# Order of an attention stage's last output work against the next stage's first blocks

## What was changed

At each of the three passages TensorE's order was: decay products, blocks 0 to 3, the projection of chunk 2, the transposes of chunk 3, blocks 4 and 5. It becomes: decay products, the projection of chunk 2, block 0, the transposes of chunk 3, block 1, blocks 2 to 5. ScalarE's `og_high` of chunk 3 stood behind `raw_out` of block 3; it now stands ahead of `raw_out` of block 0. VectorE's `residual` of chunk 2 and `og_part` of chunk 3 stood behind the convolutions of blocks 2 and 3; they now stand ahead of those of blocks 0 and 1. In ScalarE's `local` the place of `decays` stays as it was. At the end of the last stage the order is unchanged.

```diff
@@ -769,6 +769,13 @@
                                         h == 0, h == NH - 1)
                 ins.then_inc(f, 1)
 
+            def outputs_end(s, between):
+
+                project_out(s, NCH - 2)
+                between(0)
+                transpose_out(s, NCH - 1)
+                between(1)
+
             def local(s, blocks, before=None):
                 for n in blocks:
                     block_products(s, n)
@@ -818,18 +825,12 @@
                 for t in (NCH - 2, NCH - 1):
                     ready(pe, ("ln", t), s)
                 decay_products(s)
-                block_products(s, 0)
-                block_products(s, 1)
-                block_products(s, 2)
-                block_products(s, 3)
-                project_out(b, NCH - 2)
-                transpose_out(b, NCH - 1)
-                local(s, range(4, NQK), b)
+                outputs_end(b, lambda n: block_products(s, n))
+                local(s, range(2, NQK), b)
             b = At(None, nst - 1)
             for c in range(NCH):
                 recur(b, c)
-            project_out(b, NCH - 2)
-            transpose_out(b, NCH - 1)
+            outputs_end(b, lambda n: None)
             ready(pe, ("WO", NCH - 2), b)
             project_out(b, NCH - 1)
 
@@ -1103,9 +1104,6 @@
             def local(s, first, before=None):
                 for n in range(first, NQK, 2):
                     convolve(s, (n, n + 1))
-                    if n == 2 and before is not None:
-                        residual(before, NCH - 2)
-                        og_part(before, NCH - 1)
                 token_scales(s)
                 for c in range(NCH):
                     scores(s, c)
@@ -1177,8 +1175,7 @@
                 for c in range(NCH):
                     recur(b, c, s)
                 decays(s)
-                mean_squares(b, NCH - 1)
-                gated(b, NCH - 1)
+                outputs_end(b)
                 convolve(s, (0, 1))
                 decays_end(s)
                 local(s, 2, b)
@@ -1301,17 +1298,15 @@
                     rows = slice(SUB * q, SUB * q + SUB)
                     sc.activation(T1[rows, :, rows], Tc[rows, 0:NCHH, :], ACT.Copy).then_inc(t_placed, 1)
 
-            def local(s, before=None):
+            def local(s):
                 for n in range(NQK):
                     raw_out(s, n)
-                    if n == 1 and before is not None:
+                    if n == 1 and not s.first():
                         decays(s)
                     if n == 1 and s.first():
                         prep.piece_high(act, NSTG)
                     if n >= 2:
                         silu(s, n - 2)
-                    if n == 3 and before is not None:
-                        outputs_end(before)
                     if n == 3 and s.first():
                         decays(s)
                 gates(s, 0, 0)
@@ -1416,7 +1411,8 @@
                         xn_high(s, range(0, NCH // 2))
                     if c == 2:
                         xn_high(s, range(NCH // 2, NCH))
-                local(s, b)
+                outputs_end(b)
+                local(s)
             b = At(None, nst - 1)
             for c in range(NCH):
                 recur(b, c)
```

## What the kernel has to compute

```python
# x: (2048, 512); xn = layernorm(x)
q = silu(conv4(xn @ Wq)); k = silu(conv4(xn @ Wk)); v = silu(conv4(xn @ Wv))   # conv4: 4 taps along the tokens
q = l2norm(q) * 64 ** -0.5; k = l2norm(k)
beta = sigmoid(xn @ Wb); g = -exp(A_log) * softplus(xn @ Wa + dt_bias)
for each token t:                                   # S: state of each head, 64 x 128
    S = S * exp(g[t])
    S = S + outer(k[t], (v[t] - k[t] @ S) * beta[t])
    o[t] = q[t] @ S
o = o * rsqrt(mean(o * o) + 1e-5) * norm_weight * silu(xn @ Wg)
out = x + o @ Wo + ffn(xn)
```

## Where the time went without the edit

| | us |
|---|---|
| median of 3 runs (lowest to highest) | 1008.49 (1007.76 to 1009.78) |
| the profiled execution's own time | 1008.49 |
| its span in the profile | 1006.8 |
| TensorE busy in the span | 889.1 (88%) |
| VectorE busy | 634.3 (63%) |
| ScalarE busy | 488.3 (48%) |
| GpSimd busy | 338.2 (34%) |

### Profiler output for the unedited kernel

One profiled execution on the slowest core, in us unless ns is written; L12 is line 12 of the kernel. 1 busy time (PEld: TensorE's weight loads), 2 busy tenths in 40 slices (PEclk: granted clock), 3 DMA queues, 4 the chain that ended last, 5 costly groups with the idle time before them and its releaser, 6 DMA issues. The chain is left out here.

```text
span 1006.8 us, 16131 instructions
## 1 busy us (share of the span) xinstructions
PE 889.1 (88%) x5976; PEld 507.9 (50%) x5976; DVE 634.3 (63%) x1463; ACT 488.3 (48%) x1110; POOL 338.2 (34%) x362
## 2 busy tenths in 40 slices
PE   3878499989899999799999898476999999999898
PEld 1544276555576565676564675122444444444333
DVE  5789947777657768567869355299860660570620
ACT  3565636546745557645557453265850550450510
POOL 2384901374811365612457411583420000000000
PEclk9979769999769989689989598578899999999999
DMA  6411100100201100102000001612731011101101
GB/s 190 161 44 50 43 2 22 64 22 1 64 2 64 33 10 1 64 2 84 21 2 1 22 8 46 214 35 78 234 127 53 33 42 53 31 0 52 32 21 42
DMA packets 31566, 52.16 MB, mean 52 GB/s; under 512 B 10235, under 2 KB 14204, under 8 KB 31494
## 3 DMA queue, kind: packets, MB, share of 16 engines
q1 hardware_dynamic: 23550, 31.98, 9.4%
q0 software_dynamic: 4224, 13.37, 4.2%
q10 hardware_dynamic: 3720, 5.85, 1.7%
HBM read 33.36 MB, written 18.41 MB: 51 GB/s over the span
## 5 line engine op out<-in xcount | busy, mean ns | idle before, releaser
L1940 ACT ACTIVATE sg<-pg 128x512 f32<-128x512 f32 x64 | 37.7, 591 | 147.1 <-PE pg L1841 147.1
L2056 DVE SCALAR_TENSOR_TENSOR yr<-pd,yr 128x512 f32<-128x512 f32 x16 | 11.1, 692 | 148.1 <-PE pd L1852 148.1
L1850 PE MATMUL pd<-dw,it 128*128 128x512 f16 x256 | 97.6, 381 | 1.5 <-DVE it L2051 1.5
L1851 PE MATMUL pd<-dw,it 128*128 128x512 f16 x256 | 97.8, 382 | 0.0
L1852 PE MATMUL pd<-dw,it 128*128 128x512 f16 x256 | 97.7, 382 | 0.0
L1750 POOL DMA_DIRECT2D yr<-y_attn x16 | 8.7, 546 | 241.3 <-DMA out<-yr 241.3
L560 PE MATMUL bank<-x_hi,w_hi 128*128 128x512 f16 x192 | 75.4, 393 | 5.8 <-ACT gate L1218 3.0
L560 PE MATMUL bank<-x_lo,w_hi 128*128 128x512 f16 x192 | 75.0, 391 | 0.0
L560 PE MATMUL bank<-x_hi,w_lo 128*128 128x512 f16 x192 | 74.9, 390 | 0.0
L1443 POOL TENSOR_TENSOR rn<-t,mhalf 128x6 f32<-128x6 f32 x16 | 22.7, 1416 | 131.7 <-DVE t L1074 131.7
L2047 DVE TENSOR_TENSOR hh<-sg,pu 128x512 f32<-128x512 f32 x64 | 43.9, 687 | 14.0 <-ACT sg L1940 9.1
(11 more groups left out here) (252 smaller groups left out, 2334.5 us busy)
## 6 DMA issues: line engine op xcount, KB each, us to landing
xb<-in_x SPq DMA_DIRECT2D x4, 1024.0 KB, 5.0
xr<-in_x SPq DMA_DIRECT2D x16, 256.0 KB, 2.6
y_attn<-xr SPq DMA_DIRECT2D x16, 256.0 KB, 2.0
down_rows<-dn SPq DMA_DIRECT2D x4, 1024.0 KB, 7.8
yr<-y_attn POOLq DMA_DIRECT2D x16, 256.0 KB, 2.8
out<-yr SPq DMA_DIRECT2D x16, 256.0 KB, 2.0
xn_hi<-x_hi POOLq DMA_DIRECT2D x4, 512.0 KB, 3.1
xn_lo<-x_lo POOLq DMA_DIRECT2D x4, 512.0 KB, 4.1
```

The lines of the kernel that those rows point to most:

```text
L1850: nc.tensor.matmul(ps[:], it_hi[:, i, tok], dw[:, i, 0, :], start=i == 0, stop=False)
L1851: nc.tensor.matmul(ps[:], it_hi[:, i, tok], dw[:, i, 1, :], start=False, stop=False)
```

## Expected

TensorE has no gap at block 1, and ScalarE's and GpSimd's chain sets the solve's start. 4.54 - 1.52 = 3.0 us, three passages 9.0, less small waits 8.5: 1017.0 us, 8 times in 10 between 1011.5 and 1020.5.

## Measured

Change in run time: +1.1%.

| | before | after |
|---|---|---|
| median, us (lowest to highest) | 1009.13 (1007.76 to 1011.34) | 1020.90 (1019.25 to 1023.78) |
| ratio, 95% interval | | 1.0109 (1.0088 to 1.0131) |
| profiled execution's own time | 1008.49 | 1017.11 |
| its span | 1006.8 | 1015.5 |

The changed kernel is 1.1% slower, 11 us by the ratio. The profiled execution was the quickest of the changed kernel; its span is 8.7 us longer than that of the kernel before.

A forecast was written before the change was run, and what follows sets the result against it.

The forecast's parts named there:

- Block 1 comes 4.54 us later, and the first pair of convolutions with it: At each passage, projection and transposes ahead of block 1's end make it and the first pair 4.54 us later.
- The second pair and its halos simply follow: In each passage's convolutions, ScalarE's decay table loads, second pair and halos follow the first pair; no gap absorbs the 4.54 us.
- VectorE's move gives back 1.52 us, since residual and low part no longer stand before the third pair: Between second and third pair, 1.52 us of VectorE work now fits into the wait for block 1; third pair 3.0 later.
- The delay passes through to the end of the stage: Behind the third pair, ScalarE's and GpSimd's value-block chain sets the solve's start, so the 3.0 us a passage stays.
- 0.5 us off for waits that shrink: Over the three passages, small waits shrink a little, taking the sum from 9.0 to 8.5 us.
- TensorE's clock as a risk: Near the scores, new TensorE waits could let its clock fall and add some us; no chance given.

## Afterwards

### Why the prediction was right in direction and near in size, and wrong in two terms

The main cause: TensorE now does the last stage's projection (3.89 us) and transposes (0.65 us) before block 1 of the next stage instead of behind block 3. That saves TensorE nothing, since it had no gap there, and it starves the engines behind it. VectorE's first convolution step of block 1 moves from 6.37 to 10.91 us after its copy of the decay products, and the first passage from one stage to the next (from that copy to VectorE's copy of the norm sums) grows from 27.24 us to 31.12. With TensorE's order alone changed, and ScalarE's and VectorE's left as they were, the passages took 31.22 us: the whole loss of the passages is there. Three of them come to 10.7 us, and the kernel became 11 us slower (ratio 1.0109, 1.0088 to 1.0131).

The forecast was 8.5 us more, 1017.0 us, with a range of 1011.5 to 1020.5. By the ratio the kernel before, at 1008.49 us, became 1019.5; the median itself, 1020.90, lies 0.4 us above that range. The step that made the forecast right, block 1's delay, was worked out and measured. That the sum came near is in part luck, as one term was missing and another had the wrong reason.

- **Block 1 comes 4.54 us later, and the first pair of convolutions with it.** Right to the hundredth for block 1. That the projection drives what follows was shown by leaving half of it (1.94 us) out of the changed kernel: block 1's first step came 1.80 us sooner, and the six multiply-add steps of the third pair (blocks 4 and 5) 1.79 us, with all orders kept. That kernel took 1009.38 us, but it also has 5.8 us less work on TensorE, and the kernel before wasn't run with the same half left out.
- **The second pair and its halos simply follow.** This step failed. (A halo is the few tokens at a block's edge, which GpSimd copies; the second pair is blocks 2 and 3.) The pair also became longer: its six multiply-add steps took 5.26 us instead of 4.05. GpSimd's mask of chunk 0, which lay beside VectorE's residual (the projection added to x) and low part (the fp16 rest of chunk 3's output) before, now falls into them, and one step of 0.74 us takes 1.96. The sum had no term for it. With a mask of one head instead of six the longest step was 0.885 us and the passage 30.05 us, so the clash costs 1.07 us a passage. The same smaller mask in the kernel before left the time (ratio 1.0003) and the passages as they were; there TensorE's norm sums end the passage.
- **VectorE's move gives back 1.52 us, since residual and low part no longer stand before the third pair.** This step failed too, though its amount came out about right, by luck. With VectorE's move undone and the rest of the change kept, a passage took 31.23 us instead of 31.12: the move gives back 0.1 us. What gives 1.6 us back is TensorE's own order. The projection no longer stands ahead of blocks 4 and 5, so TensorE ends block 5 as early as ever (its six blocks take 20.07 us from the decay products in both kernels) while the second pair comes later. In the kernel before, ScalarE stood idle 1.42 us for block 5's bank and VectorE 1.36 us for the halo made from it (of the latter 0.48 us goes away with the smaller mask on GpSimd, the rest doesn't); in the changed kernel ScalarE takes the bank without a wait for TensorE. From the end of the second pair's multiply-add steps to the start of the third's it was 4.56 us before, 2.92 in the changed kernel, and 3.03 with residual and low part back between them. That TensorE's place for block 5 does it is read from these waits; no run moved blocks 4 and 5 by themselves.
- **The delay passes through to the end of the stage.** Right. From the copy of the norm sums to the query scales the changed kernel took 21.93 us against 21.39 to 21.88 before, and from there to the solve 31.97 to 31.99 against 30.31 to 31.99; nothing was made up there.
- **0.5 us off for waits that shrink.** The wrong way: the other terms gave 9.0 us, the passages measured 10.7. In the first passage 4.54 for block 1, 1.21 more for the mask and 1.64 less for the third pair's wait make 4.11 us, which is how much later the third pair's multiply-add steps began; the passage grew by 3.88, as VectorE had waited 0.16 us for TensorE's norm sums before and doesn't now. In the other two it had waited 0.35 and 0.88 us, and they grew by 3.67 and 3.15. This slack at the end of a passage is what did shrink.
- **TensorE's clock as a risk.** In part. TensorE now waits 2.75 us for block 5's bank, and in the seven microseconds behind this wait, in the first passage, the granted clock was 0.69 in one profile and 0.50 in another, where the kernel before had 1.00. But the kernel before had a low clock in its other two stages as well (0.86 and 0.88 from the norm sums to the query scales; the changed kernel 0.88, 0.87 and 0.86), so the wait isn't shown to be the cause. In one of two profiles of the changed kernel the norm sums fell into the low stretch, which made two passages 33.75 us long; about 2 us of each came back in the same stage.

The Trainium skill, "SBUF — State Buffer", section "Who interferes with whom", says that a VectorE instruction with two SBUF inputs contends with a GpSimd instruction that reads SBUF, and one with a single SBUF input outside the two-port modes does not. The trace agrees with both halves: the convolution step reads two SBUF tiles and took 1.96 us beside the mask instead of 0.74, while the two instructions of the low part, whose other input is in PSUM, took 1.01 us beside the mask before the change and 1.02 us without it after.

What stays open. The medians with TensorE's order alone (1025.11 us) and with VectorE's move undone (1022.94) lie above the changed kernel's (1020.90, and 1019.78 beside the latter) by more than their passages do. Leaving out half of the projection, and the smaller mask, gained 8 and 6.5 us by the ratios where the passages show 3.8 and 3.2. The eight profiles show two steps outside the passages.

- Before the solve, the stretch from the inverse to the solve's first copy takes 4.6 us or 6.3. It took 4.6 in all ten stages in which the granted clock was 1.00 from the query scales to the inverse's end, and 6.3 in all fourteen in which it was 0.93 there. The kernel before has one short stretch of three, the changed kernel none or two, and the one with half a projection three. Why a stage kept its clock isn't shown.
- Stage 0, which no edit touches, took 3 to 4 us longer in four of the eight profiles. The first passage began at 188.98 us (TensorE's order alone), 188.73 (VectorE's move undone), 187.47 (half a projection) and 187.68 (the changed kernel with the smaller mask), against 184.3 to 185.1 in the others. In these four TensorE's granted clock was 1.00 from 72 to 82 us, in the others 0.67. GpSimd's additions for the value blocks then came sooner and lay beside VectorE's setup for the feed-forward part, whose steps slowed. The same step in the kernel before and with TensorE's order alone:

```profile
83.82 1.11 DVE L387 TENSOR_TENSOR W<-inv 128x384 f32<-128x384 f32 x1
```

```profile
83.90 2.21 DVE L387 TENSOR_TENSOR W<-inv 128x384 f32<-128x384 f32 x1
```

So each kernel's time also depends on which of these steps its executions take, and why one takes more of them than another isn't shown. A version that keeps block 1 in its place and moves only ScalarE's and VectorE's parts wasn't tried either: those parts wait for transposes that stand behind the blocks in TensorE's order.

### What to carry to other kernels

When an engine without a gap feeds a chain of slower stages, ask of a reordering when each product is handed over, not how much work there is: 4.54 us of work put before the second product made the whole chain later, though TensorE's own work ended at the same time. Take what is given back from the stage's own waits in the trace, and not from the length of the instructions that moved; here undoing the move of 1.5 us of work changed the passage by 0.1, while a wait of 1.4 us for a block that didn't get later was gone. And when a chain shifts against another engine's, look at what will now run side by side: the same GpSimd mask cost the passage nothing beside residual and low part, and 1.1 us beside the convolutions.

### What the hardware showed beyond that

GpSimd's mask itself slowed down in the clash too. The mask of chunk 0 before and after (start, duration):

```profile
203.05 1.47 POOL L1470 TENSOR_TENSOR eg<-upto,g 128x768 f32<-128x768 f32 x1
```

```profile
204.76 1.98 POOL L1466 TENSOR_TENSOR eg<-upto,g 128x768 f32<-128x768 f32 x1
```

VectorE lost 1.21 us and GpSimd 0.51. The rows look as if each waited for the other in turn: the mask started at 204.76 within a step that VectorE had begun at 204.67, and ended at 206.74; VectorE's next step began at 205.33 and ended at 207.28, 0.54 us after the mask. The other clash is older than the change: the first step of a convolution (a multiplication by one tap, 128x512) took 0.48 us alone and 1.24 to 1.29 us where a square of 1.04 us ran on GpSimd, in both kernels.
